# Three of 104 gather tiles by single rows in the first pass of a three-pass graph kernel

## The edit

In the first pass a third tile of each iteration (tile 15 of slab 2) comes by single rows: rows 0 to 27 by SyncE, the other 100 by ScalarE, four of them in each of 25 of the 28 group steps, from step 18 of the iteration before to step 14. In the first iteration SyncE also brings the 40 rows that ScalarE's steps 18 to 27 would bring. The second and third pass stay at two tiles. In all passes the row numbers of a tile are now loaded straight from the index input, 128 numbers an iteration and tile, and VectorE multiplies them into places right after it has added the tile; the transposed loads, the turning on TensorE and the table in memory go. SyncE reads places into registers 32 at a time instead of 16. In the preparation the split of the edge weights moves ahead, the loads of the node columns go behind the store of the split weights, and the two rows of ones under them are loaded instead of set by VectorE. The last iteration of VectorE is written out by itself.

```diff
@@ -57,16 +57,35 @@
 GROUPS = [(c, c) for c in range(NC_)]
-BATCH = 16
-HAND = [(V - 1, 23, ((1, 0, 32), (2, 32, 96), (3, 96, P))), (2, 23, ((0, 0, 64), (1, 64, P)))]
-HAND_OF = {"conv0": 2, "conv1": 2, "last": 2}
+BATCH = 32
+HAND = [(V - 1, 23, ((1, 0, 32), (2, 32, 96), (3, 96, P))), (2, 23, ((0, 0, 64), (1, 64, P))), (2, 15, ())]
+HAND_OF = {"conv0": 3, "conv1": 2, "last": 2}
 ROW_BYTES = {"conv0": 384, "conv1": 384, "last": 384}
+ACT_LO = 28
+ACT_AHEAD, ACT_UNTIL, ACT_AT_ONCE, ACT_BATCH = 18, 15, 4, 20
 SPARE = 0
-def hand_rows(tiles, j):
-
-    return [(HAND[h], h, lo, hi) for h in range(tiles) for at, lo, hi in HAND[h][2] if at == j]
+def hand_rows(tiles, j, first):
+
+    rows = [(h, lo, hi) for h in range(tiles) for at, lo, hi in HAND[h][2] if at == j]
+    if tiles == len(HAND) and j == 0:
+        rows.insert(0, (tiles - 1, 0, ACT_LO + (ACT_AT_ONCE * (NC_ * V - ACT_AHEAD) if first else 0)))
+    return rows
+
+
+def act_rows(q):
+
+    turns = [*range(ACT_AHEAD, Q), *range(ACT_UNTIL)]
+    if q not in turns:
+        return range(0)
+    lo = ACT_LO + ACT_AT_ONCE * turns.index(q)
+    return range(lo, lo + ACT_AT_ONCE)
+
+
+def last_share(j, h):
+
+    return j == (HAND[h][2][-1][0] if HAND[h][2] else 0)
@@ -224,6 +243,7 @@
         fits = sb("fits", [1, 1], I32)
+        hand_n = [sb(f"hand_n{h}", [1, P], I32) for h in range(len(HAND))]
         hand_i = [sb(f"hand_i{h}", [1, P], I32) for h in range(len(HAND))]
...
@@ -358,43 +373,23 @@
-            def load_hand_nodes(self, sp):
-                for n, (slab, t, _) in zip(self.hand_c, HAND):
-                    src = a["src_t"].rearrange("(k v) p t -> v t p k", v=V)[slab, t].unsqueeze(2)
-                    sp.dma_start(n[:].unsqueeze(2), src, allow_slow_non_contiguous=True).then_inc(early["handin"], 16)
-
-            def hand_numbers(self, v, sem):
-                v.wait_ge(early["handin"], 16 * len(HAND))
-                for n, f in zip(self.hand_c, self.hand_f):
-                    v.tensor_copy(f[:], n[:]).then_inc(sem, 1)
-
-            def turn_hand_nodes(self, pe, numbers, ident_in, sem, banks):
-                pe.wait_ge(ident_in, 16)
-                pe.wait_ge(numbers, len(HAND))
-                for f, bank in zip(self.hand_f, banks):
-                    pe.transpose(bank, f[:], ident[:]).then_inc(sem, 1)
-
-            def hand_places(self, v, turned, sem, banks):
-                v.wait_ge(turned, len(HAND))
-                for n, bank in zip(self.hand_n, banks):
-                    v.tensor_scalar(n[:], bank, float(4 * C), None, ALU.mult).then_inc(sem, 1)
-
             def load_ones(self, act, s):
             def load_cols(self, act, s):
-                act.wait_ge(s["set_dst"], 16)
-                act.wait_ge(s["set_near"], 16 * len(self.near_halves))
                 act.dma_start(sums[0:C, :], a["x_cols"]).then_inc(early["cols"], 16)
-
-            def products(self, pe, s, base_bank, count_bank, hand_banks):
+                act.wait_ge(s["set_base"], 1)
+                for i in (C, C + 1):
+                    act.dma_start(sums[i:i + 1, :].rearrange("o (t p) -> o t p", p=P),
+                                  ones[0:1, :].unsqueeze(1).to_broadcast([1, NPAD // P, P])).then_inc(early["cols"], 16)
+
+            def products(self, pe, s, base_bank, count_bank):
                 base_f = self.base_f
                 pe.matmul(count_bank, ones[:], tmp[:, 10:14], start=True, stop=True).then_inc(s["set_pe"], 1)
-                self.turn_hand_nodes(pe, s["hand_f"], s["ident"], s["hand_t"], hand_banks)
@@ -455,7 +450,6 @@
                 go(v.tensor_copy(fits[:], tmp[0:1, 2:3]))
-                go(v.memset(sums[C:C + 2, :], 1.0))
                 done()
...
@@ -595,34 +592,46 @@
                 def load_hand(sp, h, k):
-                    sp.dma_start(hand_i[h][:], hand_at[h:h + 1, bass.ds(k * P, P)]).then_inc(s[f"hand_idx{h}"], 16)
-
-                def store_hand_places(sp):
-                    sp.wait_ge(s["hand_made"], len(HAND))
-                    for h, n in enumerate(prep.hand_n):
-                        sp.dma_start(hand_at[h:h + 1, :].rearrange("o (k p) -> (o k) p", p=P), n[:]).then_inc(s["hand_kept"], 16)
-                    for x in (h1_all, p_all):
-                        sp.dma_start(x[NPAD:NPAD + 1, :], ones[0:1, 0:C]).then_inc(s["hand_kept"], 16)
-                    sp.wait_ge(s["hand_kept"], 16 * (len(HAND) + 2))
+
+                    slab, t, _ = HAND[h]
+                    numbers = a["src_t"].rearrange("(k v) p t -> v t k p", v=V)[slab, t]
+                    sp.dma_start(hand_n[h][:].unsqueeze(2), numbers[bass.ds(k, 1), :].unsqueeze(2),
+                                 allow_slow_non_contiguous=True).then_inc(s[f"hand_idx{h}"], 16)
+
+                def hand_places(v, h, k):
+                    v.wait_ge(s[f"hand_idx{h}"], 16 * (k + 1))
+                    v.tensor_scalar(hand_i[h][:], hand_n[h][:], float(4 * C), None, ALU.mult).then_inc(s[f"place{h}"], 1)
+
+                def place_rows(eng, h, rows, places):
+                    slab, t, _ = HAND[h]
+                    to = got[slab][:].bitcast(U8)
+                    for p in rows:
+                        eng.dma_start(to[p:p + 1, 4 * t * C:4 * t * C + ROW_B],
+                                      bytes_of[bass.ds(places[p], ROW_B)].unsqueeze(0)).then_inc(s[f"hand{h}"], 16)
+
+                def read_places(engine, h, lo, hi):
+
+                    _, places = nc.values_load_multi_w_load_instructions(
+                        hand_i[h][0:1, lo:hi], engines=(engine,), min_val=0, max_val=4 * C * (NPAD - 1),
+                        skip_runtime_bounds_check_because="src names rows of the table, and the padding its last one")
+                    return dict(zip(range(lo, hi), places))
+
+                def wait_place(eng, h, k):
+                    slab, t, _ = HAND[h]
+                    eng.wait_ge(s[f"place{h}"], k + 1)
+                    eng.nop(nofuse=True)
+                    if not opening(k):
+                        eng.wait_ge(s["add"], Q * (k - 1) + NC_ * slab + t // CH + 1)
+                    eng.nop(nofuse=True)
-                    for (slab, t, _), h, lo, hi in hand_rows(HANDS, j):
-                        sp.wait_ge(s[f"hand_idx{h}"], 16 * (k + 1))
-                        sp.nop(nofuse=True)
-                        if not opening(k):
-                            sp.wait_ge(s["add"], Q * (k - 1) + NC_ * slab + t // CH + 1)
-                        sp.nop(nofuse=True)
-                        to = got[slab][:].bitcast(U8)
+                    for h, lo, hi in hand_rows(HANDS, j, opening(k)):
+                        wait_place(sp, h, k)
                         for at in range(lo, hi, BATCH):
                             end = min(at + BATCH, hi)
-                            _, places = nc.values_load_multi_w_load_instructions(
-                                hand_i[h][0:1, at:end], engines=(mybir.EngineType.SP,), min_val=0, max_val=4 * C * (NPAD - 1),
-                                skip_runtime_bounds_check_because="src names rows of the table, and the padding its last one")
-                            for p, place in zip(range(at, end), places):
-                                sp.dma_start(to[p:p + 1, 4 * t * C:4 * t * C + ROW_B],
-                                             bytes_of[bass.ds(place, ROW_B)].unsqueeze(0)).then_inc(s[f"hand{h}"], 16)
-                        if hi == P and not final:
+                            place_rows(sp, h, range(at, end), read_places(mybir.EngineType.SP, h, at, end))
+                        if last_share(j, h) and not final:
                             load_hand(sp, h, k + 1)
@@ -741,6 +750,13 @@
                 def prepare(v):
+                    if split_edges:
+                        go, done = chain(v, s["wcut"])
+                        for i in range(2):
+                            for c, (bank, at) in enumerate(cuts):
+                                v.wait_ge(s["wx"], c + 1)
+                                v.wait_ge(s[f"wp{i}"], c + 1)
+                                v.tensor_tensor(bank, bank, w_p[i][:, at], ALU.subtract).then_inc(s[f"wrest{i}"], 1)
                     if not split_edges:
@@ -767,13 +783,6 @@
                     if split_edges:
-                        go, done = chain(v, s["wcut"])
-                        for i in range(2):
-                            for c, (bank, at) in enumerate(cuts):
-                                v.wait_ge(s["wx"], c + 1)
-                                v.wait_ge(s[f"wp{i}"], c + 1)
-                                v.tensor_tensor(bank, bank, w_p[i][:, at], ALU.subtract).then_inc(s[f"wrest{i}"], 1)
-                        prep.hand_numbers(v, s["hand_f"])
                         go(v.memset(w_hid1[:], 0.0))
@@ -789,12 +798,10 @@
                         go(v.tensor_copy(w_hid1[:, C:C + R], tail_f[:]))
-                        prep.hand_places(v, s["hand_t"], s["hand_made"], hand_banks)
```

(69 more changed lines are left out.)

## The computation

```python
def _gine_conv(x, src, dst, e, W1, b1, W2, b2):
    msg = jax.nn.relu(x[src] + e)
    agg = jax.ops.segment_sum(msg, dst, num_segments=x.shape[0])
    h = x + agg
    h = jax.nn.relu(h @ W1 + b1)
    return jax.nn.relu(h @ W2 + b2)

# first half: two convolutions over edges with e = relu(edge_attr @ W_l0 + b_l0) @ W_l1 + b_l1
# second half:
message = jnp.concatenate([x[row], x[col], edge_feat], axis=1)
message = _mlp(message, W_msg, b_msg, g_msg, beta_msg)
agg = jax.ops.segment_sum(message, col, num_segments=node_feat.shape[0])
return agg + node_feat
# after each half: x = _layernorm(x + half(x))
```

## Where the time went without the edit

| | before |
|---|---|
| median of three runs | 11991.96 us |
| profiled execution, its own time | 11993.72 us |
| span in the profile | 11991.9 us |
| PE busy | 9507.6 us (79%) |
| DVE busy | 7503.8 us (63%) |
| ACT busy | 4927.0 us (41%) |
| POOL busy | 8981.4 us (75%) |
| granted TensorE clock, mean | 0.667 |

### Profiler output for the unedited kernel

How to read it: one execution, slowest core, us unless ns; L and a number is a source line. 1 busy time by engine, 2 the same in 40 slices (tenths; PEclk the granted TensorE clock), 3 DMA queues, 4 the chain that set the end, 5 groups by cost and what they waited for, 6 DMA issues and landing times. The chain is left out here.

```text
span 11991.9 us, 212456 instructions
## 1 busy us (share of the span) xinstructions
PE 9507.6 (79%) x34166; PEld 6792.5 (57%) x34166; DVE 7503.8 (63%) x15608; ACT 4927.0 (41%) x11021; POOL 8981.4 (75%) x9539
## 2 busy tenths in 40 slices
PE   5877777777777888899999999977777777777777
PEld 4655555555555555566666666655555555555555
DVE  5544444444444555666666666667777777777777
ACT  3333333333333344444444444444444444444444
POOL 7777777777777777777777777767777777777776
PEclk9999999999999655555555555555555555555555
DMA  4222222222222222222222222222222222222222
GB/s 97 49 49 48 51 49 49 50 49 49 50 49 49 67 52 52 52 58 56 57 58 56 57 57 57 57 52 53 53 54 55 54 54 54 54 55 54 55 54 56
DMA packets 631635, 653.35 MB, mean 54 GB/s; under 512 B 464056, under 2 KB 464785, under 8 KB 629842
## 3 DMA queue, kind: packets, MB, share of 16 engines
q0 software_dynamic: 303552, 466.86, 18.7%
q10 hardware_dynamic: 171912, 128.24, 4.3%
q1 hardware_dynamic: 155014, 48.38, 1.9%
HBM read 604.81 MB, written 39.47 MB: 54 GB/s over the span
## 5 line engine op out<-in xcount | busy, mean ns | idle before, releaser
L1359 PE MATMUL ps_pre<-w_e,conv_hid 97*128 97x96 f32 x12896 | 3270.3, 433 | 1058.4 <-DVE conv_part L693 1044.7
L1359 PEld LDWEIGHTS ps_pre<-w_e,conv_hid 97*128 97x128 f32 x12896 | 2874.9, 327 | 1798.2 <-issue 1283.6
L1359 PE MATMUL ps_pre<-last_w_q,last_hid 128*128 128x96 f32 x6448 | 1627.0, 432 | 1042.5 <-issue 783.5
L1359 PEld LDWEIGHTS ps_pre<-last_w_q,last_hid 128*128 128x128 f32 x6448 | 1440.1, 327 | 1430.7 <-issue 1285.9
L675 ACT ACTIVATE conv_part<-ps_pre 128x384 bf16<-128x384 f32 x1736 | 815.9, 470 | 3259.6 <-DVE ps_pre L734 3249.6
L289 POOL DMA_INDIRECT early_got<-p_rows,early_idx x1612 | 1521.7, 944 | 521.3 <-issue 447.7
L289 POOL DMA_INDIRECT early_got<-h_rows,early_idx x1612 | 1526.1, 947 | 513.2 <-issue 457.2
L699 PE MATMUL ps_win<-conv_part,conv_hot 128*112 128x288 bf16 x6448 | 1905.1, 446 | 1.5 <-DVE conv_part L693 1.3
L289 POOL DMA_INDIRECT early_got<-in_x_rows,early_idx x1612 | 1524.2, 946 | 496.2 <-issue 447.2
L289 POOL DMA_INDIRECT last_got<-p_rows,early_idx x1550 | 1463.7, 944 | 472.7 <-issue 421.8
L289 POOL DMA_INDIRECT conv_got<-h_rows,early_idx x1550 | 1462.7, 944 | 472.7 <-issue 425.1
(11 more groups left out here) (260 smaller groups left out, 10566.3 us busy)
## 6 DMA issues: line engine op xcount, KB each, us to landing
conv_got<-in_x_rows SPq DMA_DIRECT2D x7936, 0.4 KB
conv_got<-h_rows SPq DMA_DIRECT2D x7936, 0.4 KB
last_got<-p_rows SPq DMA_DIRECT2D x7936, 0.4 KB
conv_row<-ea_parts ACTq DMA_DIRECT2D x372, 84.5 KB
last_row<-ea_parts ACTq DMA_DIRECT2D x372, 84.5 KB
early_got<-in_x_rows,early_idx POOLq DMA_INDIRECT x1612
early_got<-h_rows,early_idx POOLq DMA_INDIRECT x1612, 2.5
early_got<-p_rows,early_idx POOLq DMA_INDIRECT x1612
```

What stands on the lines that cost most here:

```text
L1359: mm = pe.matmul(ps["pre"][q % 2][:, t * C:(t + 1) * C], hid[q % 2][0:P if last else C1, t * P:(t + 1) * P], w_q[j % U][:, c * C:(c + 1) * ...
```

## Measured

Change in run time: +0.48%.

| | before | after |
|---|---|---|
| median | 11992.42 us | 12050.08 us |
| ratio | | 1.0048, interval 1.0033 to 1.0063 |
| span in the profile | 11991.9 us | 12049.5 us |
| start of the second pass (its first gather) | 3976.35 us | 4035.97 us |
| start of the third pass | 7967.28 us | 8025.44 us |

The kernel became 57.7 us slower. The first pass alone is 59.6 us longer; the second takes 3989.5 us instead of 3990.9, and the third 4024.1 instead of 4024.6.

The account below looks back on a forecast made before the run. The prediction took GpSimd's gathers to set the first pass's pace: 38.7 us saved, less 22.5 us of longer hold at iteration 6, about -16 us, giving 11976 us, range 11945 to 12015.

Parts of the forecast that it names:

- The gain: First pass, GpSimd: one gather of 1.248 us less in each of 31 iterations, 38.7 us in all.
- A hold at iteration 6: First pass: GpSimd, kept near TensorE from iteration 6, waits about 22.5 us longer because SyncE's rows end later.
- a start at 52 us: SyncE was to start its single rows near 52 us instead of 101.13, through the reordered preparation.
- a first iteration of 128 us: SyncE's first iteration, with 324 single rows, was to take about 128 us.
- later ones of 120 us: SyncE's later first-pass iterations, with 28 more rows at 0.385 us a row, were to take 120 us each.
- the one on ScalarE: First pass: ScalarE's 100 row issues fit into time in which it waits for the adds; no cost counted.
- its sum for the first pass: First pass: -38.7 us for the gathers plus 22.5 us for the longer hold, about -16 us.
- The forecast way to the other side: ScalarE's rows slow SyncE's to 0.43 us; its 131 us iteration sets the pace, kernel near 12,090 us; slower overall: 0.20.
- the second and third pass count for nothing: Passes two and three keep their 102 gathers, so no change in time was counted for them.

## Looking back

### Why the prediction was wrong

The main cause of the measured outcome: in the first pass GpSimd is kept near TensorE from iteration 6 on, and the third tile of single rows makes the other engines late in two ways that this rule turns into lost time. They cost 48.2 us once and 52.5 us in 21 small holds, against 38.7 us that the gather less saves and a hold of 2.4 us of before that is gone. With the rule put off to iteration 30 the same kernel took 11950.88 us, 41.3 us less than before and 99.2 us less than the change.

**The gain was right.** The prediction took one gather of 1.248 us off each of 31 iterations, 38.7 us. With GpSimd held nowhere the gain was 41.3 us, which is that and the hold of 2.4 us of before.

**A hold at iteration 6 was forecast by the right mechanism, and too small.** It was to grow by 22.5 us and grew by 45.8, from 2.4 to 48.2: SyncE's rows of iteration 5 ended at 803.9 us and not at 780, 39.0 us later than before, and GpSimd would have begun iteration 6 some 7 us sooner. The terms that were mis-sized are SyncE's: a start at 52 us (measured 55.8), a first iteration of 128 us (142.6), later ones of 120 us (122.3). The largest is the first iteration, and most of it is the first 68 rows, at 0.55 us each. The earlier start put them beside the loads of the preparation, with the DMA engines 97% busy; that this is what slowed them was not tested. After that the rows were cheap enough: 160 of them took 60.8 us, 0.38 us each. But ahead of the stretches of 160 and 96 rows came about 2.5 us without an issue, between a load of row numbers and the first row, where there had been 1.4 us; that the larger batches of register reads moved time out of the rows into these gaps is likely and was not tested. That the hold is this lag was tested: with ScalarE's loop written out, holding GpSimd from iteration 12 on, where the lag was 9.9 us and not 40.6, left a hold of 17.0 us and 11965.03 us, against 11998.14 us with the hold at iteration 6.

**The step that failed is the one on ScalarE.** The prediction said that 100 issues fit into time in which ScalarE waits for the adds, and put their cost at nothing. Over an iteration there is such time: before, ScalarE waited 63.5 of 128 us for the adds. At the turn, between the last activation and the next iteration, there was none. There the first thing that ScalarE does in an iteration, the copy of a piece of edge features, had followed the last activation at once; now it came 3.8 us behind it, after four issues of 1.2 us in all, which overlap the activation in part, and 3.0 us in which the loop, lengthened by the rows, jumped back. TensorE's idle time at the turn rose from 4.4 to 8.4 us, and GpSimd was held about 2.5 us beyond its ordinary gap, in 21 iterations: 52.5 us where the prediction had nothing. Of the 75.8 us between its sum for the first pass (-16.2) and what the first pass became (+59.6) these are the greater part; the hold at iteration 6 is the other 23.3. The same trace shows the jump as the cause: iterations 8, 9 and 30, into which no jump leads, have the row issues, and neither the gap of 3 us nor a hold. With ScalarE's pass written out, so that the issues stay and the jump goes, these holds vanished and the kernel took 11998.14 us, 51.9 us less than the change. With the issues moved away from the turn and the jump left, the holds were halved and it took 12022.56 us.

The Trainium skill, "Runtime: NRT & Kernel Launch", section "Instruction fetch mechanics", says that most engines hold 512 instructions, filled in blocks of 256, and that a taken branch to a place outside of this window has to fetch it first. The traces agree as far as they go: the gap is there with a loop that has the row issues in it and gone without a jump, and the instruction queue moved more packets from 2000 to 2257 us. These are the lines of that queue, in the DMA view of that stretch, first before, then after (packets, MB, share):

```profile
q14 instruction: 13, 0.11, 0.2%
```

```profile
q14 instruction: 24, 0.20, 0.2%
```

With two tiles only it was 15 packets, and with ScalarE written out 18. The lines do not say for which engine a packet is, and the length of the loop in instructions is shown by no run here. So the jump is shown as the cause, and that the loop outgrew the window is argued from the page.

**The forecast way to the other side did not occur.** Rows from ScalarE were to slow SyncE's to 0.43 us each, so that SyncE would set the pace. From the 69th on SyncE's rows took 0.38 us, and with GpSimd not held SyncE followed 126 us an iteration. The time came out slower all the same, by another path.

**That the second and third pass count for nothing was right.** The second took 1.5 us less than before, the third 0.6 us less; with the third tile taken out and all else of the change kept, the kernel took 11988.18 us, 0.9996 of before (0.9987 to 1.0006).

### What to carry to other kernels

Busy shares and waits summed over an iteration say nothing of its turn, where the next iteration starts: follow the last operations of one iteration and the first of the next on each engine, and ask which engine waits for them. Work put into a loop can have two prices, its own time and a longer jump back; here the second was paid even with the issues moved away from the turn. Where the pacing engine is told to wait for the others, as here, a lag of theirs at that point is not won back; price such a rule when work moves to the slower side, and see whether it can start later.

### What the runs showed of the hardware

The jump back of a loop can be free or cost 3 us: ScalarE's took no visible time before the change and with two tiles, and left 2.2 to 3.2 us without work with 100 row issues in the loop. The same 31 iterations written out one behind the other ran without such gaps, and so did the turns at which one loop ended and the next began.

Single-row DMAs issued back to back by SyncE took 0.34 us each (28 in 9.46 us), by ScalarE 0.30 us (4 in 1.21 us); with the DMA engines 97% busy, SyncE's took 0.55 us each (68 in 37.06 us, register reads included).
